# Fewer idle matmuls at the start, and the first products over all 128 columns of TensorE

## The edit

The fill ahead of the first product is 2816 columns (11 matmuls of 256) in place of 3584 (14). `fill_behind` gives 512 columns for the first four steps of the first chunk in place of 768; behind step 0 the fill goes entirely, since step 0 leaves the loop. The first product of x, the first product of the state and the projection of the rest of the first chunk are made with all 128 output columns at once, in place of two halves of 64. The order of the instructions that stay is the same.

```diff
 def fill_behind(c, s):
     if c == 0:
-        return 512 if s in S_XP0 else 768
+        return 512 if s in S_XP0 or s < 4 else 768
...
-FILL_FIRST, FILL_ROUTING, FILL_MASKING = 3584, 2048, 512
+FILL_FIRST, FILL_ROUTING, FILL_MASKING = 2816, 2048, 512
...
-            def step(t, q, s):
+            def step(t, q, s, whole=False):
...
-                tiled(sum_of(t, q, s), Wh_sb, last, summed, start=False, stop=True, skip_group_check=True)
+                tiled(sum_of(t, q, s), Wh_sb, last, summed, whole, start=False, stop=True,
+                      skip_group_check=True)
...
             keep_busy(spare, FILL_FIRST, True)
             pe.wait_ge(head_x_loaded, 16)
-            tiled(first_sum, Wx_sb, x_of(0)[:, 0:B], None, start=True, stop=True)
-            for s in range(C):
+            tiled(first_sum, Wx_sb, x_of(0)[:, 0:B], None, True, start=True, stop=True)
+            step(0, 0, 0, True)
+            tiled(pre[:, 0, B:N], Wx_sb, x_of(0)[:, B:N], None, True, start=True, stop=True)
+            for s in range(1, C):
                 step(s, 0, s)
-                if s == 0:
-                    tiled(pre[:, 0, B:N], Wx_sb, x_of(0)[:, B:N], None, start=True, stop=True)
                 if s in S_XP0:
```

## The program it belongs to

```python
xp = jnp.einsum('bld,de->ble', x, Wx)            # x: (2, 512, 128), Wx: (128, 128)
def step(h, xt):
    h_new = jnp.tanh(xt + h @ Wh)
    return (h_new, h_new)
_, hs = jax.lax.scan(step, h0, jnp.swapaxes(xp, 0, 1))   # h0 = cond_1024
...
router_logits = hs @ Wr + br
onehot = one_hot(argmax(router_logits), 8)
h = gelu(einsum('bsd,edh->bseh', hs, W1) + b1)   # W1: (8, 128, 384)
y = einsum('bseh,ehd->bsed', h, W2) + b2         # W2: (8, 384, 128)
out = x + einsum('bsed,bse->bsd', y, onehot)
```

## The kernel as it stood

| | us |
|---|---|
| time before, median of 3 | 313.49 |
| the profiled execution, its own time | 313.57 |
| its span | 311.7 |
| TensorE matmuls busy (PE) | 307.7 |
| weight loads busy (PEld) | 223.8 |
| ScalarE busy (ACT) | 118.5 |
| VectorE busy (DVE) | 106.6 |

### Profiler output for the unedited kernel

The page is one execution under the profiler, slowest core; times in us unless marked ns, Lnnn a source line. Parts: engine busy times, 40 slices in busy tenths (PEclk is TensorE's granted clock), DMA queues, the critical chain, the costliest instruction groups (busy, mean ns, idle before and its releaser), DMA issues.

```text
span 311.7 us, 18766 instructions
## 1 busy us (share of the span) xinstructions
PE 307.7 (99%) x8671; PEld 223.8 (72%) x8671; DVE 106.6 (34%) x553; ACT 118.5 (38%) x670; POOL 1.1 (0%) x15
## 2 busy tenths in 40 slices
PE   8999999999999999999999999999999999999996
PEld 6667777777777777777777777777777777777775
DVE  0764233232333223233241333223233231423334
ACT  3873333343333333333333333334333333333322
POOL 1000000000000000000000000000000000000000
PEclk9999999999999999999999999999999999999999
DMA  7700000000000000000000000000000000000000
GB/s 257 268 3 5 4 8 4 2 8 5 8 2 9 4 4 8 2 9 4 8 4 4 8 4 9 2 4 8 4 9 2 8 5 4 6 4 8 4 8 7
DMA packets 4414, 5.79 MB, mean 19 GB/s; under 512 B 2672, under 2 KB 2928, under 8 KB 4336
## 3 DMA queue, kind: packets, MB, share of 16 engines
q1 hardware_dynamic: 4112, 4.52, 4.4%
q10 hardware_dynamic: 224, 0.08, 0.1%
HBM read 4.07 MB, written 0.52 MB: 15 GB/s over the span
## 4 chain that ended last, share of the span: by engine, by line
PE 99%; issue 0%; DVE 0%
PE pre L456 45%; PE spare L456 24%; PE z L456 14%; PE y L456 13%; PE mask L456 2%; PE z L522 0%; DVE y_sb L411 0%
## 5 line engine op out<-in xcount | busy, mean ns | idle before, releaser
L456 PE MATMUL spare<-const-bfloat16-1.0 128*64 128x192 bf16 (+3 forms) x1466 | 159.8, 258 | 0.8 <-PEq L603 0.8
L456 PEld LDWEIGHTS pre<-state,head_h_sb 128*64 128x64 f32 x2044 | 101.1, 134 | 81.7 <-ACT state L257 72.4
L257 ACT ACTIVATE state<-pre 128x2 f32<-128x2 f32 x511 | 87.9, 172 | 182.4 <-PE pre L456 175.6
L456 PE MATMUL pre<-state,head_h_sb 128*64 128x2 f32 x2044 | 144.7, 208 | 0.1
L456 PEld LDWEIGHTS spare<-const-bfloat16-1.0 128*64 128x64 bf16 (+1 forms) x1466 | 78.8, 113 | 1.6 <-issue 0.8
L456 PE MATMUL y<-gm_hi,W_pair 128*64 128x64 f16 (+1 forms) x1488 | 55.5, 196 | 0.0
L456 PE MATMUL z<-hm_hi,W_pair 128*64 128x64 f16 (+1 forms) x1488 | 53.0, 196 | 0.0
L319 DVE CUSTOM_DVE_ANT_0 g_lo<-g,g_hi 128x64 f16<-128x64 f32 x48 | 10.8, 225 | 91.3 <-ACT g L282 91.3
L456 PEld LDWEIGHTS y<-gm_hi,W_pair 128*64 128x64 f16 (+1 forms) x1488 | 40.1, 112 | 0.0
L456 PEld LDWEIGHTS z<-hm_hi,W_pair 128*64 128x64 f16 (+1 forms) x1488 | 38.8, 112 | 0.3 <-DVE hm_hi L369 0.3
L456 PE MATMUL z<-hm_lo,W_pair 128*64 128x64 f16 (+1 forms) x744 | 30.6, 196 | 0.0
(11 more groups left out here) (58 smaller groups left out, 141.6 us busy)
## 6 DMA issues: line engine op xcount, KB each, us to landing
W_sb<-in_W_dram SPq DMA_DIRECT2D x3, 512.0 KB, 5.1
W_sb<-in_W_dram SPq DMA_DIRECT2D x6, 256.0 KB, 6.4
x_sb<-in_xT_dram SPq DMA_DIRECT2D x1, 480.0 KB, 7.9
out_dram<-y_sb SPq DMA_DIRECT2D x15, 32.0 KB, 1.5
b_sb<-in_bias_dram SPq DMA_DIRECT2D x1, 256.0 KB, 8.0
head_x_sb<-in_head_x_dram SPq DMA_DIRECT2D x1, 96.0 KB, 2.2
head_h_sb<-in_head_h_dram ACTq DMA_DIRECT2D x1, 65.0 KB, 2.4
small_sb<-in_small_dram SPq DMA_DIRECT2D x1, 8.0 KB, 7.7
```

What stands on the lines that cost most here:

```text
L257: nc.scalar.activation(state[:, q, s, :], sum_of(t, q, s), ACT.Tanh).then_inc(s_ready, 1)
L456: one = nc.tensor.matmul(out[own], weights[:, own], moving, **flags)
```

## Measured

The kernel needs nearly the same time, 0.20% more.

The changed kernel takes 314.02 us, the median of 14 executions (313.59 to 314.35), against 313.40 us for the kernel before, also 14 executions (312.67 to 313.80). The ratio is 1.0020 with a 95% interval of 1.0012 to 1.0029, so it is slower by about 0.62 us. The profiled execution took 313.76 us, with a span of 312.0 us (before: 313.57 and 311.7).

The account below looks back on a forecast made before the run. The prediction took TensorE to bound the start, with 512 dependent steps after it: 0.66 us gained less 0.15 us for the slow pace is 0.51 us, giving 313.0 us, range 312.6 to 314.0.

Parts of the forecast that it names:

- TensorE sets the pace: Start of the kernel: TensorE bounds it, 512 steps of 0.58 us hang on each other, so the first tanh's gain stays.
- Eleven matmuls end at 3.21 us: Fill before the first product of x: ends just after loads landing at 2.95 and 3.16 us; product starts 0.66 us earlier.
- The slow stretch costs 0.15 us: First products and product of step 1: at the 1.2 GHz pace about 0.15 us more; full width may save some.
- The pace doubles at about 4.3 us: Start of the kernel: TensorE's pace doubles at about 4.3 us; the 0.15 us loss assumes that moment stays.
- The strongest way to a slower kernel: Thinner work from 3.2 us: clock rises later, six to eight steps take 0.15 to 0.3 us more, 314.3 us; slower: 0.18.

## Afterwards

### Why the prediction was wrong

The prediction was 313.0 us, 0.51 us faster, in a range of 312.6 to 314.0. Measured were 314.02 us against 313.40, a ratio of 1.0020 (1.0012 to 1.0029). The direction was wrong. In what follows "the pace doubles" is the moment near the start at which TensorE goes from the pace of 1.2 GHz to that of 2.4 GHz; the four weight loads of a step that took 0.42 us take 0.20 from there on.

**The main cause is the full width of the first three products.** With the width alone put into the kernel before, it took 315.03 us against 313.80, a ratio of 1.0047 (1.0032 to 1.0063). The shortened fill alone gave 0.9998 (0.9982 to 1.0013), and the thinner work behind the first steps alone 1.0008 (0.9992 to 1.0025). The change without the width gave 1.0007 (0.9994 to 1.0020). The width was also slower in the other two pairs that differ in nothing else: 1.0027 against 0.9998 with the shortened fill, 1.0021 against 1.0008 with the thinner work (here, and for the whole change against the change without the width, the intervals overlap). In the whole change it accounts for about 0.4 of the 0.62 us; the other 0.2 us, what the change without the width costs, is not told apart from nothing. The width alone costs more than the whole change, so the other two parts give some of it back. The width acts in two ways:

- It costs time by itself. At the slow pace of the start, the groups of two loads and two matmuls over 128 columns follow each other in 0.38 to 0.43 us; the groups of four loads and four matmuls of 64 columns in 0.16 to 0.22. In three pairs of kernels that differ in the width and were slow up to the second tanh, this tanh came at 4.99 against 4.58, 5.51 against 4.96, and 6.07 against 5.60 us: 0.41 to 0.55 us later. The first of these pairs is the change with and without its width, and the difference of its two ratios (1.0020 and 1.0007, 0.4 us) is of the same size. At the first tanh the width costs only 0.09 us (4.62 against 4.53 with all 14 fill matmuls).
- In every one of the five traces with wide products TensorE's pace doubled late, between 8.0 and 12.7 us. In the five without them it doubled at 4.0, 4.3, 5.4, 6.7 and 8.9 us. Until then a step takes 0.68 us with 512 columns of fill behind it, or 0.80 with 768, in place of 0.58. The 1.23 us that the width alone costs exceeds the 0.47 us of its own loads; the slow steps are what the trace shows for the rest. That the width puts off the pace rests on ten traces in all, and one of those without it was late too (8.9 us); how the chip decides on the moment was not tested.

The steps of the prediction, one by one:

- *TensorE sets the pace, and what the first tanh gains goes through to the end.* Right in kind. In the two traces the ninth tanh lay 0.86 us later after the change and the last one 0.57; the 0.28 us between them is the mean step (0.5810 and 0.5804 us), which differs by as much between two traces of the changed kernel. The spans differ by only 0.3 us (311.7 and 312.0), as the last store took 2.3 us to land before and 2.0 after.
- *Eleven matmuls end at 3.21 us, after both loads; the first product starts 0.66 us earlier and waits for no load.* Right for the halves: with the shortened fill alone the first tanh came 0.64 us earlier. With the width it was not: the product's start moved by 0.78 us (3.87 to 3.09), of which 0.14 is only that a wide product starts earlier beside the last fill matmul (3.73 with the long fill), and its weight load waited for the DMA of Wx until 3.06 us. Three fill matmuls fewer then moved the first tanh by 0.50 us in place of 0.64, so the wait costs 0.14 us.
- *The slow stretch costs 0.15 us, and the full width, with half the instructions, may save some.* This step failed. The number of instructions was taken for the cost. Half the instructions took 0.41 to 0.55 us more up to the second tanh. The first tanh gained 0.41 us, where the same kernel in halves gained 0.63; of the difference 0.09 us is the width and 0.14 the wait for the DMA. A page of the Trainium skill, "TensorE: Matmul & The Clock Gate", section "LDWEIGHTS (loading the stationary operand)", says that the time of a weight load goes with its columns. By that rule two loads of 128 columns and four of 64 would take the same. The traces show 0.38 to 0.43 us against 0.16 to 0.22 for the groups with their matmuls, so here the measurement decides; they also show why the halves are shorter: two loads of 64 columns start 7 ns apart (3.865 and 3.872 us before the change) and run beside each other, while two of 128 start 0.21 us apart (3.445 and 3.659 us after it).
- *The pace doubles at about 4.3 us, if that moment stays.* This step failed and is the larger miss. It was read from one trace. A second trace of the kernel before has it at 6.7 us, and two traces of the changed one at 9.6 and 12.7. The prediction named the condition and gave it too little weight: the sum had 0.15 us for the slow pace, and the trace after the change shows 1.28 us lost in the first eight steps. Of that 0.19 us is the width (the first step takes 0.87 us, and 0.68 with halves), and the rest is the slow pace. The Trainium skill, page "TensorE: Matmul & The Clock Gate", section "What's actually happening", says that the number of slow matmuls at the start varies between runs of one kernel; the traces agree, with 4.3 against 6.7 us for the same instructions.
- *The strongest way to a slower kernel: thinner work puts the rise off, and six to eight steps take 0.15 to 0.3 us more, 314.3 us.* The picture was close to the trace: eight steps were slow, by 0.04 to 0.29 us. Its cause was the wrong one. With the full fill behind the steps put back and the rest of the change kept, the kernel took 314.51 us against 313.66, and a slow step 0.80 in place of 0.68 us. The thinner work alone gave 1.0008 (0.9992 to 1.0025). The smaller fill shortens slow steps. That the price came near was in part luck.

What stays open: why the width puts the pace off, and whether the short fill and the thin work together put the rise off on the average. Their one trace has it at 8.9 us, but the kernel took 313.75 us against 313.66, with an interval from 0.9994 to 1.0020.

### What to carry to other kernels

The moment at which TensorE reaches its full pace depended here on the instructions (late in all five traces with wide products) and also moved between executions of one kernel (4.3 and 6.7 us). So a change near the start of a kernel must be judged by the spread of many executions, not by one trace. To find the moment, look at the length of like weight loads (here 0.42 us for four against 0.20) or at where the entries of the granted clock begin, since its mean may read 1.00 throughout. Fewer and wider instructions are no gain by themselves: before the pace had doubled, a small fp32 product made over 128 columns at once took about twice the time of the same product in two halves of 64.

### What the runs showed of the hardware

- The mean granted clock read 1.00 in eight traces and 0.999 in two, while the four loads of a step took 0.29 to 0.45 us up to one moment and 0.20 after it. The first entry of the clock in each trace starts at that moment (4.31 us before, 9.62 after), at full clock, with none ahead of it. The fill of 256 columns took 0.22 us a matmul in the slow stretch.
- With unchanged instructions the moment lay at 4.3 and 6.7 us, or at 9.6 and 12.7 us, while all that came before it agreed within 0.02 us. At tanh 12 this made 0.77 and 0.84 us. The executions of the kernel before spread over 1.1 to 1.6 us.
- At the slow pace, weight loads and products of two fp32 columns in two halves of 64 ran beside each other, their loads 7 ns apart: a group of four loads took 0.16 to 0.22 us, one of two loads of 128 columns 0.38 to 0.43.
- A weight load of 128 columns started together with the last fill matmul, also over 128 columns (both at 3.52 us), where the loads in halves started 0.35 us after it (3.87 us). With the shorter fill such a load had to wait for its DMA, which cost 0.14 us at the first tanh.
